# A four-layer network on one core: where layers 1, 2 and 3 begin, and when three norms run

### What does this kernel compute?

```python
x = x + s * g                                # layer 0
xn = _layernorm(x, axis=-1)                  # layer 1
s = _L1_attn_ref(xn, ...)                    # RMS norm of xn, gated linear recurrence
g = _silu(_L1_ffn_ref(xn, ...))              # 8 heads x 5 experts of q, k, v; attention
x = x + s * g
xn = _layernorm(x, axis=-1)                  # layer 2
s = _L2_attn_ref(xn, ...)                    # z@wq@fcq_w+b etc., 16 heads; weights joined first
g = _silu(_L2_ffn_ref(xn, ...))              # 8 experts, the top 2 of a softmax
x = x + s * g
xn = _layernorm(x, axis=-1)                  # layer 3
s = _L3_attn_ref(xn, ...)
g = _silu(_L3_ffn_ref(xn, ...))
x = x + s * g
```

### What does the change do?

Four things. Layer 1: only group 0 is normed ahead of the slots; groups 1 to 7 are centred in slots 1, 4, 8, 12, 16, 20 and 24, with the other steps one and three slots later. Layer 2: the joining of the weights, the norm and the reading into `z` and keys run inside layer 1's slots 481 to 580, one residual group at a time; the joint products take two banks instead of four, `z` and keys one bank each instead of two. Layer 2's end: Silu of groups 4 to 7 comes one and two slots later, behind the copies of its slot, and 5 route steps run in each negative slot instead of 3 (the four ahead of them are gone). Layer 3: the norm waits for each residual group by itself, and once for layer 2's last exponential. Some buffers of layer 1 change places in on-chip memory.

```diff
@@ class Norm
+    def tensor_centre(self, pe, on, g):
+        ...
+        on.wait_ge(s["residual"], base - GROUPS + g + 1)
+        ...
+        mm(pe, self.cent[g % 3][:, :], k.center_w, cols(k.xT, g)).then_inc(s["ln_cent"], 1)
-    def tensor(self, pe, on, beside=iter(()), logits=None):
+    def tensor(self, pe, on, beside=iter(()), logits=None, by_group=False):
         on.wait_ge(s["consts_landed"], 16)
-        on.wait_ge(s["residual"], base)
+        if not by_group:
+            on.wait_ge(s["residual"], base)
@@ class Layer1
-        self.norm = Norm(k, n, self.prod, k.bank[3:7], (self.xr, self.norm_w))
+        self.norm = Norm(k, n, (*self.p, self.pt[0]), k.bank[3:7], (self.xr, self.norm_w))
...
+    THEN = L1_UNITS * BATCH + 1
+    CENTRED = (1, 4, 8, 12, 16, 20, 24)
...
     def tensor_ahead(self, pe, on):
+        on.wait_ge(self.k.sem["residual"], GROUPS * self.n)
+        self.norm.tensor_centre(pe, on, 0)
         self.tensor_merge(pe, on)
-        for _ in range(3):
-            yield
+        self.norm.tensor_variance(pe, on, 0)
         self.tensor_route(pe, on, 0)
...
     def tensor(self, pe, on):
-        self.norm.tensor(pe, on, self.tensor_ahead(pe, on))
+        self.tensor_ahead(pe, on)
...
                 self.tensor_product(pe, on, slot)
+            if (c := self.centred(slot)) is not None:
+                self.norm.tensor_centre(pe, on, c)
+            if (c := self.centred(slot, 1)) is not None:
+                self.norm.tensor_variance(pe, on, c)
...
+            if slot >= self.THEN:
+                self.then.tensor_early(pe, on, slot - self.THEN)
@@ class Layer2
-        self.norm = Norm(k, n, self.p[0:3], k.bank[0:4])
+        self.norm = Norm(k, n, self.p[0:3], (b[0], b[3], b[4], b[1]))
-        self.b_keys, self.b_z = b[4:6], b[6:8]
+        self.b_joint, self.b_z, self.b_keys = b[0:2], b[5], b[6]
...
+    JOINT_READ = (5, 10, 12, 14, 15, 16)
+    CENTRED = (17, 26, 30, 34, 38, 42, 46, 75)
+    READ = (36, 38, 40, 42, 44, 47, 51, 80)
+    TABLES = (1, 62)
+    def tensor_early(self, pe, on, step):
+        if step == 0:
+            self.joining = self.tensor_joint(pe, on)
+        else:
+            next(self.joining, None)
+        if (g := self.at(step, self.CENTRED)) is not None:
+            on.wait_ge(self.k.sem["l2_joint"], self.JOINT)
+            if g > 0:
+                self.after.wait_scores_read(on)
+            self.norm.tensor_centre(pe, on, g)
+        if (g := self.at(step, self.CENTRED, 2)) is not None:
+            self.norm.tensor_variance(pe, on, g)
+        if (g := self.at(step, self.READ)) is not None:
+            self.tensor_z(pe, on, g)
...
-    COUNTS, STAGED, PAIRS, JOINS, SILU, RESIDUALS = (5, 8), 11, 32, (108, 118), (112, ALL), (113, ALL + 1)
+    COUNTS, STAGED, PAIRS, JOINS, RESIDUALS = (5, 8), 11, 32, (108, 118), (113, ALL + 1)
+    SILUS = {112: (0, 1, 2, 3), ALL + 1: (4,), ALL + 2: (5, 6, 7)}
@@ class Layer3
-        self.norm.tensor(pe, on, beside=self.tensor_taps(pe, on), logits=self.tensor_logits)
+        on.wait_ge(s["l2_exp"], 4 * L2_UNITS * GROUPS)
+        self.norm.tensor(pe, on, beside=self.tensor_taps(pe, on), logits=self.tensor_logits, by_group=True)
```

More of the change, by code:

```diff
@@ L192, in __init__ @@
         self.cent, self.var = banks[0:3], banks[3]
-    def tensor(self, pe, on, beside=iter(()), logits=None):
+    def tensor_centre(self, pe, on, g):
+        k, s, base = self.k, self.k.sem, GROUPS * self.n
+        if self.n == 0:
+            on.wait_ge(s[f"landed{g}"], 16)
+        on.wait_ge(s["residual"], base - GROUPS + g + 1)
+        on.wait_ge(s["ln_done"], base + g - 2)
+        if self.rms is not None:
+            on.wait_ge(s["rms_done"], g - 2)
+        mm(pe, self.cent[g % 3][:, :], k.center_w, cols(k.xT, g)).then_inc(s["ln_cent"], 1)
@@ L195, in tensor, with tensor_variance @@
+    def tensor_variance(self, pe, on, g):
+        k, s, base = self.k, self.k.sem, GROUPS * self.n
+        on.wait_ge(s["ln_sq"], base + g + 1)
+        on.wait_ge(s["ln_rstd"], 2 * (base + g) - 1)
+        if self.rms is not None:
+            on.wait_ge(s["rms_root"], 2 * g - 1)
+        mm(pe, self.var[:, :], k.mean_w, self.sq[g % 3]).then_inc(s["ln_var"], 1)
+    def tensor(self, pe, on, beside=iter(()), logits=None, by_group=False):
         k, s, base = self.k, self.k.sem, GROUPS * self.n
@@ L196, in tensor @@
         on.wait_ge(s["consts_landed"], 16)
-        on.wait_ge(s["residual"], base)
+        if not by_group:
+            on.wait_ge(s["residual"], base)
         for step in range(GROUPS + 3):
             if step < GROUPS:
[L200 to L206, removed]
+                self.tensor_centre(pe, on, step)
@@ L207, in tensor @@
             next(beside, None)
             if 0 <= step - 1 < GROUPS:
[L209 to L214, removed]
+                self.tensor_variance(pe, on, step - 1)
             if logits is not None and step >= 3:
@@ L216, in tensor, with scalar_square, scalar_root @@
                 logits(pe, on, step - 3)
-    def scalar(self, a, on, beside=iter(())):
+    def scalar_square(self, a, on, g):
+        s, base = self.k.sem, GROUPS * self.n
+        on.wait_ge(s["ln_cent"], base + g + 1)
+        on.wait_ge(s["ln_done"], base + g - 2)
+        a.activation(self.sq[g % 3], self.cent[g % 3][:, :], ACT.Square).then_inc(s["ln_sq"], 1)
+    def scalar_root(self, a, on, g):
+        k, s, base = self.k, self.k.sem, GROUPS * self.n
+        on.wait_ge(s["ln_var"], base + g + 1)
+        a.activation(self.sq[g % 3], self.var[:, :], ACT.Ln, bias=k.eps_ln).then_inc(s["ln_rstd"], 1)
+        on.wait_ge(s["ln_rstd"], 2 * (base + g) + 1)
+        a.activation(self.sq[g % 3], self.sq[g % 3], ACT.Exp, scale=-0.5).then_inc(s["ln_rstd"], 1)
+        if self.rms is not None:
+            x = cols(self.rms[0], g)
+            a.activation(x, self.var[:, :], ACT.Ln, bias=k.eps_both, scale=1.0 + 1e-6).then_inc(s["rms_root"], 1)
+            on.wait_ge(s["rms_root"], 2 * g + 1)
+            a.activation(x, x, ACT.Exp, scale=-0.5).then_inc(s["rms_root"], 1)
@@ L221, in scalar @@
         on.wait_ge(s["consts_landed"], 16)
-        on.wait_ge(s["residual"], base)
+        if not by_group:
+            on.wait_ge(s["residual"], base)
         for step in range(GROUPS + 1):
             if step < GROUPS:
[L225 to L228, removed]
+                self.scalar_square(a, on, step)
@@ L240, in scalar, with vector_normed @@
-            next(beside, None)
+                self.scalar_root(a, on, step - 1)
+            next(beside, None)
+    def vector_normed(self, v, on, g):
+        k, s, base = self.k, self.k.sem, GROUPS * self.n
+        on.wait_ge(s["ln_rstd"], 2 * (base + g) + 2)
+        v.tensor_tensor(cols(k.xn, g), self.cent[g % 3][:, :], self.sq[g % 3], ALU.mult).then_inc(s["ln_done"], 1)
+        if self.rms is not None:
+            x, weight = self.rms
+            on.wait_ge(s["rms_root"], 2 * g + 2)
+            v.scalar_tensor_tensor(out=cols(x, g), in0=self.cent[g % 3][:, :], scalar=weight, in1=cols(x, g),
+                                   op0=ALU.mult, op1=ALU.mult).then_inc(s["rms_done"], 1)
@@ L242, in vector @@
     def vector(self, v, on, beside=iter(())):
-        k, s, base = self.k, self.k.sem, GROUPS * self.n
-        on.wait_ge(s["residual"], base)
+        on.wait_ge(self.k.sem["residual"], GROUPS * self.n)
         for g in range(GROUPS):
             next(beside, None)
[L247 to L253, removed]
+            self.vector_normed(v, on, g)
@@ L1301, in __init__ @@
         spare = Arena(k.regions[0], REGION_WORDS[0], L1_SPARE)
+        self.xr = spare.take(TOKENS)
         self.heads_mixed = spare.ring(2, L1_PIECES * P)
-        self.xr = spare.take(TOKENS)
         self.fo, self.mixed = work.take(GW), work.ring(2)
-        self.gate_in, self.u, self.h = work.take(GW), work.ring(2), work.ring(2)
         self.mx, self.rs = work.ring(4, 8), work.ring(2, 2 * L1_H)
-        self.norm = Norm(k, n, self.prod, k.bank[3:7], (self.xr, self.norm_w))
+        self.norm = Norm(k, n, (*self.p, self.pt[0]), k.bank[3:7], (self.xr, self.norm_w))
         b = k.bank
@@ L1314, in __init__ @@
                   "l1_comb_out", "l1_fo", "l1_silu", "l1_gated")
-        self.misc_free = self.turn_free = None
+        self.misc_free = self.turn_free = self.then = None
     SMALL, BIG = 16 * 7, 16 * 5
@@ L1755, in combined, with wait_products_read, wait_scores_read, wait_outputs_read @@
         return None
+    def wait_products_read(self, on):
+        on.wait_ge(self.k.sem["l1_prod"], L1_UNITS * BATCH)
+    def wait_scores_read(self, on):
+        on.wait_ge(self.k.sem["l1_exp"], 2 * L1_H * BATCH)
+    def wait_outputs_read(self, on):
+        on.wait_ge(self.k.sem["l1_o"], 2 * BATCH)
+    def wait_sums_turned(self, on):
+        on.wait_ge(self.k.sem["l1_add"], 4 * (L1_UNITS // L1_E) * BATCH)
+        on.wait_ge(self.k.sem["l1_turn_mm"], 4 * BATCH)
+    CENTRED = (1, 4, 8, 12, 16, 20, 24)
```

(108 more changed lines are left out.)

50 lines of the change are left out of this document (25 added, 25 removed).

### What did one profiled run look like?

The page is one execution under the profiler, slowest core; times in us unless marked ns, Lnnn a source line. Parts: engine busy times, 40 slices in busy tenths (PEclk is TensorE's granted clock), DMA queues, the critical chain, the costliest instruction groups (busy, mean ns, idle before and its releaser), DMA issues.

```text
span 2749.7 us, 39371 instructions
## 1 busy us (share of the span) xinstructions
PE 2442.9 (89%) x13848; PEld 1570.4 (57%) x13848; DVE 1819.8 (66%) x3844; ACT 1293.5 (47%) x3379; POOL 1247.0 (45%) x1120
## 2 busy tenths in 40 slices
PE   6688699999999999977977999999988579898988
PEld 3476345555555555554544666666544357676776
DVE  5677676787777877764856878886665365655623
ACT  4576424334343343332544777765565124554442
POOL 1553177777777777760654344331001521333431
PEclk8799799999999999997888999999998688989998
DMA  4464300000000000007511232221101251212113
GB/s 171 135 202 139 97 1 1 1 1 1 1 1 1 1 1 1 1 1 219 114 38 49 71 82 80 73 80 45 31 22 39 81 146 43 65 34 61 40 43 98
DMA packets 189332, 158.81 MB, mean 58 GB/s; under 512 B 101408, under 2 KB 168480, under 8 KB 188320
## 3 DMA queue, kind: packets, MB, share of 16 engines
q1 hardware_dynamic: 166352, 90.25, 12.0%
q0 software_dynamic: 22784, 66.05, 7.7%
HBM read 126.49 MB, written 59.51 MB: 68 GB/s over the span
## 4 chain that ended last, share of the span: by engine, by line
PE 35%; DVE 8%; ACT 5%; issue 3%; another core or an unknown queue 2%; DMA 0%; POOL 0%; SPq 0%; POOLq 0%; ACTq 0%; DVEq 0%
PE bank L65 30%; PE bank L2165 4%; DVE work L2100 1%; ACT work L2126 1%; ACT L3365 1%; DVE work L3481 1%; DVE work L2144 1%; DVE work L3428 0%; DVE work L3483 0%; DVE work L3632 0%; DVE weights_even L3428 0%; DVE work L3597 0%; DVE work L2173 0%; PE bank L692 0%
## 5 line engine op out<-in xcount | busy, mean ns | idle before, releaser
L65 PE MATMUL bank<-work 64*128 64x256 f32 (+5 forms) x4384 | 604.0, 356 | 45.8 <-ACT work L2126 10.3
L1539 POOL TENSOR_TENSOR work<-work 128x512 f32<-128x512 f32 x384 | 500.8, 1304 | 256.7 <-DVE work L1531 236.3
L65 PEld LDWEIGHTS bank<-work 64*128 64x128 f32 (+4 forms) x4384 | 419.4, 172 | 255.7 <-issue 155.0
L65 PE MATMUL bank<-weights_odd,normed_channels 128*128 128x512 f32 (+2 forms) x1088 | 511.4, 571 | 26.3 <-DVE work L1531 24.4
L1531 DVE TENSOR_TENSOR work<-bank,work 128x512 f32<-128x512 f32 x360 | 246.0, 685 | 154.8 <-PE bank L65 154.0
L2126 ACT ACTIVATE work<-bank,work 128x256 f32<-128x256 f32 x512 | 235.5, 472 | 219.5 <-DVE work L2113 194.8
L65 PEld LDWEIGHTS bank<-weights_odd,normed_channels 128*128 128x128 f32 x1088 | 171.3, 191 | 163.6 <-DVE work L1531 93.3
L1606 ACT ACTIVATE work<-bank,work 128x256 f32<-128x256 f32 x256 | 119.0, 469 | 290.5 <-DVE work L1593 290.4
L619 POOL DMA_INDIRECT weights_even<-in_L_Wx,expert_slots x112 | 113.3, 1012 | 274.9 <-PE bank L692 206.1
L2100 DVE TENSOR_REDUCE work<-bank 128x2 f32<-128x512 f32 x256 | 165.1, 684 | 106.5 <-PE bank L65 76.2
L3072 POOL TENSOR_TENSOR weights_odd<-weights_odd 128x512 f32<-128x512 f32 x40 | 52.8, 1321 | 316.9 <-ACT weights_odd L3067 316.9
(11 more groups left out here) (357 smaller groups left out, 4285.9 us busy)
## 6 DMA issues: line engine op xcount, KB each, us to landing
filter_matrices<-in_L_filters SPq DMA_DIRECT2D x24, 512.0 KB, 7.7
work<-filter_matrices SPq DMA_DIRECT2D x16, 768.0 KB
weights_even<-noted_rows SPq DMA_DIRECT2D x56, 132.0 KB
noted_rows<-in_empty SPq DMA_DIRECT2D x11, 660.0 KB, 8.9
noted_rows_in<-in_empty SPq DMA_DIRECT2D x8, 660.0 KB, 10.4
weights_odd<-noted_rows_in SPq DMA_DIRECT2D x40, 132.0 KB
work<-token_rows SPq DMA_DIRECT2D x16, 256.0 KB, 3.2
token_rows_out<-in_zeros SPq DMA_DIRECT2D x6, 640.0 KB, 19.7
```

Source lines behind the costliest of these rows:

```text
L65: return pe.matmul(out, lhsT, rhs, start=first, stop=last, skip_group_check=True)
L1539: gp.tensor_tensor(self.sum_of(p), self.sum_of(p), self.product_of(p), ALU.add).then_inc(s["l1_add"], 1)
```

### What were the times without the change?

| what | us |
|---|---|
| median of 3 runs | 2752.24 (2742.21 to 2752.94) |
| the profiled execution, its own time | 2751.53 |
| its span in the trace | 2749.7 |
| TensorE busy | 2442.9 (89%) |
| VectorE busy | 1819.8 (66%) |
| ScalarE busy | 1293.5 (47%) |
| GpSimd busy | 1247.0 (45%) |
| layer 1's first product scaled / last product scaled | 333.97 / 1198.2 |
| layer 2's first score exponential | 1307.67 |
| Silu block of layer 2's last four groups, table load to end | 2018.57 to 2021.96 |
| layer 3's first and last group normed | 2036.86, 2055.53 |

### What happened to the run time?

The kernel needs nearly the same time, 0.33% more.

| | us |
|---|---|
| kernel before, median of 35 runs | 2747.11 (2737.87 to 2761.76) |
| changed kernel, median of 35 runs | 2757.11 (2744.48 to 2767.09) |
| ratio | 1.0033, 95% interval 1.0022 to 1.0045 |
| profiled execution of the changed kernel | span 2743.7 |

A forecast was written before the change was run, and what follows sets the result against it. The prediction took layer 2's opening to be bound by a chain, not a load, with TensorE paying for work moved earlier. Net gains of 23, 5 and 3 us summed to 31 us, so about 2721 us, range 2698 to 2742.

The forecast's parts named there:

- Layer 1's opening: Layer 0's last residual to layer 1's first scaled product: 39 us down to 20, net gain 5 us after the norms' cost.
- the price: Layer 1's seven other norms, standing among products with TensorE full: about 2 us a group, 14 us in all.
- Layer 2's beginning: Between layer 1's last residual and layer 2's last read: 42 of 51 us leave the path, net gain 23 us.
- the last group's own chain: Group 7's chain in layer 2's opening, the only part not run earlier: put at 9 us.
- The tail: Layer 1's last slots: about half the added work hidden from slot 517 on, growth of 18 to 20 us.
- the joining of layer 2's weights: TensorE work moved into layer 1's last slots: 13.9 us at a low clock, about 10 at full.
- Layer 3's beginning: Layer 2's end and layer 3's norm: Silu moved, a table load and a little added, net gain 3 us.
- the Silu block of 3.4 us: Layer 2's last Silu block leaves the way of the last copies; part of the 3 us net gain.
- The forecast's rival: Cross-engine waits in in-order slots cancel the opening's gain, norms slow layer 1's products: about 2765 us; slower by over 0.5%: 0.06.

### Why was the prediction wrong?

**The main cause.** The kernel got slower because layer 1's later norms, put among the products, made ScalarE load an activation table before every logarithm and exponential. One table set serves both functions, and behind a load of it by name they ran without another; the recurrence's sigmoid in slot 4 evicts it, the changed kernel doesn't ask for it again, and from there on 24 loads of 1.28 us stand in 54 us of ScalarE's time, with the products behind them. The first 50 products took 101.0 us instead of 68.8. With two loads by name in place of the 24 they took 81.9 us, and the whole kernel went from 0.33% slower than the kernel before to 0.28% faster (2738.2 against 2746.6 us).

**Layer 1's opening: the gain was right, the price was not.** The forecast was 39 us down to 20, and it became 20.7. The failed step is the price: "the seven other norms then stand among products with TensorE full, at about 2 us a group, 14 us in all". It measured 32.2 us. TensorE's part of it was right, 13.1 us with the two loads by name; 19.1 us came from ScalarE's loads, for which the forecast had no term (11.9 us in which TensorE waited, and 7.3 us by which its own work grew, at the lower granted clock for 20.4 us instead of 5.6). The kernel before shows what should have raised it: the one sigmoid among its norms brings a load of 1.28 us, and its source then asks by name for the set with both functions, with a second. The change put six groups' logarithms behind further sigmoids without that. So this part cost 13.5 us where 5 us of gain were forecast. With layer 1's opening put back alone the kernel took 2745.4 us, about 11 us less than the changed one (some 3 to 19), and no different from the kernel before within the noise.

**Layer 2's beginning: the chain was taken off, and its work was paid nearly in full.** The forecast was that 42 us leave the path between layer 1's last residual and layer 2's attention; 38.1 us did, and the last group's own chain took 11.6 us instead of 9. The failed step is "The slots from 517 on, where all the reads stand, can hide about half of the work; I expect layer 1's tail to grow by 18 to 20 us". The tail, from the last scaled product to the last residual, grew by 36.7 us. TensorE was busy 42.8 us more in it rather than 37, mostly since the joining of layer 2's weights again ran at the lower of the clock's two levels and took 16.5 us where 10 were put; and only 6 us of it fell into idle time (19.4 us idle before, 13.3 after). Of the idle time in the kernel before, 9.4 us ended on VectorE's sums over the heads, a step of a chain over GpSimd, VectorE, TensorE and ScalarE; the reads, put into it, strung GpSimd's part of that chain, the last ten weighings, out from 10.3 to 21.8 us. Moving them behind it brought it back to 14.7 us and left the tail at 86.8 us, so their place among the slots is not what costs. That what costs is TensorE's work, wherever it stands, is argued and not shown: leaving out most of the joining, with 8.3 us of TensorE's time, took 4.9 us off, and doing it twice added nothing, while the clock was at its higher level for longer. How the rest divides between norms, reads and the clock was not isolated.

**Layer 3's beginning: the number right, the place not.** 3 us were forecast, and from layer 2's last maximum to layer 3's last normed group it is 3.6 us less, in each of the six traces that have this part. The forecast let the Silu block of 3.4 us leave the way of the last copies. It did, but it landed ahead of ScalarE's step on the last mixed group, which starts only 0.8 us earlier; the other 2.8 us come behind that step, where layer 3's norm no longer waits for the last residual. That the sum still fits is in part luck.

**The sum.** Forecast: -5 - 23 - 3 = -31 us. Measured: +13.5 - 1.4 - 3.6 = +8.5 us in the traces, and +9 us (6 to 12) in the runs. The -1.4 us of layer 2's beginning is no more than noise: with the same instructions the stretch from the last product to layer 2 took 107.7 and 112.6 us in two traces. The forecast's rival, 2765 us, had both conditions close to what came: a tail that grows by all that the opening loses (36.7 against 38.1 us), and products slowed by more than the opening won (32.2 against 18.7 us). But it named waits across engines in slot order as the reason, and left the tables out, too.

### What carries over to other kernels?

Before activations are moved between others, write down ScalarE's order of functions and ask at each change which table set is loaded; a move that adds no instruction in the source can add a load to each one, and the count of ScalarE's instructions on the page gives it away at once. Work moved into a stretch where an engine looks half idle need not be hidden there; here 6 of 43 us were. Look first at what that idle time ends on: in a chain over several engines the added work can lengthen the chain. The parts of a change should be measured apart: here two loads by name turned a loss of 9 us into a gain of 8.

### What did the runs show of the hardware that was not expected?

- A logarithm and an exponential cost no load or one load each, depending on how their table set came to be loaded. In the kernel with two loads by name, behind the one at 326.62 us, a group's four logarithms and exponentials ran without any; in the changed kernel, behind a sigmoid and with no load by name, each of them had its own, 1283 ns.
- Doubling the matrix products that join layer 2's weights lengthened nothing: layer 1's tail took 85.6 against 85.7 us, with 16.4 against 30.0 us at the lower granted clock. Of the same instructions in two kernels, the stretch from the last product to layer 2 took 107.7 and 112.6 us with 42.0 and 62.4 us at the lower level. The Trainium skill, "TensorE: Matmul & The Clock Gate", section "What's actually happening", has the clock set by how busy TensorE has lately been. Past the last product that agrees: in the kernel before the low level began at 1205.8 us, within the second of two gaps of 1.6 and 1.8 us in TensorE's work, in the changed one at 1217.0 us, 1.2 us behind a gap of 2.05 us. With the products doubled the gap was 1.5 us, and the low level began 4.5 us behind it. That more work can offset its own cost this way was measured once and not repeated.
